# Feed-forward with a packed half tile and a divided down projection; cross-attention with a later wait for ones and keys in pieces

### Which function is being tuned?

```python
# B, T, D = 32, 56, 256; SK = 1500; F, E, R = 704, 8, 16
x = _layernorm(x + attn(x))
scores = einsum('bhqd,bhkd->bhqk', qh, kh) / sqrt(16)
scores = where(ki <= qi + (Sk - Sq), scores, -10000.0)
x = _layernorm(x + softmax(scores) @ v)

logits = xf @ gate_w.T
top_w, top_i = top_k(logits, 2)
w_full[row, top_i] = softmax(top_w)
base1, base3 = xf @ w1.T, xf @ w3.T
for e in range(8):
    h1 = base1 + xf @ A1[e].T @ B1[e].T * 2
    h3 = base3 + xf @ A3[e].T @ B3[e].T * 2
    act = silu(h1) * h3
    acc += w_full[:, e] * (act @ w2.T + act @ A2[e].T @ B2[e].T * 2)
x = _layernorm(x + acc)
```

### What was edited?

Feed-forward: for the last tile (64 real rows) the w1 and w3 products are written to the lower and the upper 64 partitions of one bank, and silu, gated, the low-rank product and the down projection use 64 partitions for it. The down projection is issued group by group, two groups at the seam and two after the first tile of the next chunk; the banks alternate by group; residual and normalisation follow group by group at the end. Cross-attention: TensorE and ScalarE await the ones later; keys are loaded in three pieces for each half; the feed-forward's weights are loaded between the batches, and the queue's loop is written out.

```diff
-def load_keys(nc, a, n, par, k):
-    nc.sync.dma_start(a["cT"][:, par, k, :], a["ctxT"][bass.ds(n, 1), k * P:(k + 1) * P, :]
+def load_keys(nc, a, n, par, k, u):
+    nc.sync.dma_start(a["cT"][:, par, k, u * UN:(u + 1) * UN],
+                      a["ctxT"][bass.ds(n, 1), k * P:(k + 1) * P, u * UN:(u + 1) * UN]
                       .rearrange("a p s -> p (a s)")).then_inc(a["s_cT"][par][k], 16)
...
                     for k in range(KD):
-                        sp.wait_ge(s_ma, i * 4 * HR + (par - 2) * 2 * HR + (k + 1) * HR)
-                        load_keys(nc, a, n, par, k)
-
-                with sp.Fori(1, GR) as i:
+                        for u in range(NU):
+                            sp.wait_ge(s_ma, i * 4 * HR + (par - 2) * 2 * HR + (k + 1) * HR - 2 * (NU - 1 - u))
+                            load_keys(nc, a, n, par, k, u)
+
+                for i in range(1, GR):
                     for par in range(2):
                         batch(i, par)
-                load_feed_forward(nc, a)
+                    load_feed_forward(nc, a, i)
...
-                        pe.wait_ge(s_cT[npar][k], (i + q // (2 * HR)) * 16 + 16)
+                        pe.wait_ge(s_cT[npar][k], (i + q // (2 * HR) + 1) * 16 * NU)
...
-                pe.wait_ge(s_one, 3)
                 pe.wait_ge(s_sel, 3)
                 for h in range(LEAD, HR):
                     if h == MU[1]:
                         turn_max(-1, 1, h)
                     for j in range(PG):
                         maxima_scores(-1, 1, h, j)
+                pe.wait_ge(s_one, 3)
                 body(0, True, False)
...
                         for h in range(HR):
+                            if (first, par, h) == (True, 1, LAG):
+                                act.wait_ge(s_one, 1)
...
-                act.wait_ge(s_one, 1)
...
+    if i == 2:
...
+    if i == 3:
+        nc.sync.dma_start(a["w13"][:], a["w13T"].rearrange("v (k p) n -> p v k n", p=P)).then_inc(a["s_w1"], 16)
+    if 4 <= i < 8:
...
+    if i == 8:
+        nc.sync.dma_start(a["w2"][:, 0:NF - 1, :], a["w2T"][0:(NF - 1) * P, :].rearrange("(k p) n -> p k n", p=P)
+                          ).then_inc(a["s_w2"], 16)
+        nc.sync.dma_start(a["w2"][P // 2:P, NF - 1, :], a["w2T"][(NF - 1) * P:F, :]).then_inc(a["s_w2"], 16)
...
+        LF, HALF = NF - 1, slice(P // 2, P)
...
+                    if f == LF:
+
+                        for k in range(KD):
+                            for v in range(2):
+                                nc.tensor.matmul(ps[v * P // 2:(v + 1) * P // 2, 2 * (f % 2), 0:CT],
+                                                 w13[:, v, k, f * P:f * P + P // 2], xT[:, c % 2, k, :, :, 0:T],
+                                                 start=(k == 0), stop=False, skip_group_check=True)
+                        return
...
-                        last = nc.tensor.matmul(ps[:, 2 * (f % 2) + v, 0:CT], b13[:, v, f * P:(f + 1) * P],
+                        o = ps[:, 2 * (f % 2) + v, 0:CT] if f < LF else ps[v * P // 2:(v + 1) * P // 2, 2 * (f % 2), 0:CT]
+                        last = nc.tensor.matmul(o, b13[:, v, f * P:(f + 1) * P if f < LF else f * P + P // 2],
                                                 um[:, c % 2, slot, v, :], start=False, stop=True,
                                                 skip_group_check=True)
...
-                def down(c):
...
+                def down(c, gg):
+                    if gg == 0:
+                        pe.wait_ge(s_ac, (c + 1) * NF)
+                        if c < NCH - 1:
+                            pe.wait_ge(s_mc, (c + 2) * NX)
+                    if gg >= 2:
+
+                        pe.wait_ge(s_y, c * CG + gg - 1)
+                    for f in range(NF + 1):
+                        if f == NF and gg == 0:
+                            pe.wait_ge(s_ts, c + 1)
+                        rows = HALF if f == LF else slice(0, P)
+                        for par in range(2):
+                            cols = slice((2 * gg + par) * T, (2 * gg + par + 1) * T)
+                            last = nc.tensor.matmul(
+                                ps[SLOT * par:SLOT * par + T, PB + gg % 2, gg // 2 * D:(gg // 2 + 1) * D],
+                                acc[rows, f, cols] if f < NF else ts[:, cols],
+                                w2[rows, f, :] if f < NF else b2[:],
+                                start=(f == 0), stop=(f == NF), skip_group_check=True)
+                    last.then_inc(s_o, 1)
...
                         experts(c, f, 1)
+                        if f == 0 and c > 0:
+                            down(c - 1, 2)
+                            down(c - 1, 3)
...
                     low_rank(c, NF - 1)
-                    down(c)
+                    down(c, 0)
+                    down(c, 1)
+                down(NCH - 1, 2)
+                down(NCH - 1, 3)
...
                         gated(c, f, 1)
+                        if c > 0 and f == 0:
+                            residual(c - 1, 2)
+                            residual(c - 1, 3)
...
                     low_masks(c)
-                for n in range(5):
-                    finish(NCH - 1, n)
+                    residual(c, 0)
+                    if c < NCH - 1:
+                        residual(c, 1)
+                moments(NCH - 1, 0)
+                variance(NCH - 1, 0)
+                for gg in range(1, CG):
+                    residual(NCH - 1, gg)
+                    moments(NCH - 1, gg)
+                    variance(NCH - 1, gg)
+                    apply(NCH - 1, gg - 1)
+                apply(NCH - 1, CG - 1)
```

More of the change, by code:

```diff
@@ L182, in _ @@
                     for k in range(KD):
-                        load_keys(nc, a, n, n, k)
+                        for u in range(NU):
+                            load_keys(nc, a, n, n, k, u)
                     load_natural(nc, a, n, n)
@@ L1000, in step, with load_feed_forward @@
     return c * NS + ORDER.index((f, slot))
[L1003 to L1011, removed]
-        nc.sync.dma_start(a["a2"][:, f, :, :], a["a2T"][f * P:(f + 1) * P, :, 0:R]).then_inc(a["s_w2"], 16)
-    for e in range(E):
-        nc.sync.dma_start(a["b2"][e * R:(e + 1) * R, :],
-                     a["b2T"][e // 4, e % 4 * 32:e % 4 * 32 + R, :]).then_inc(a["s_w2"], 16)
+def load_feed_forward(nc, a, i):
+    if i == 2:
+        nc.sync.dma_start(a["gate"][:], a["gateT"].rearrange("(k p) n -> p k n", p=P)).then_inc(a["s_w0"], 16)
+        nc.sync.dma_start(a["a13"][:], a["a13T"].rearrange("v (k p) n -> p v k n", p=P)).then_inc(a["s_w0"], 16)
+    if i == 3:
+        nc.sync.dma_start(a["w13"][:], a["w13T"].rearrange("v (k p) n -> p v k n", p=P)).then_inc(a["s_w1"], 16)
+    if 4 <= i < 8:
+        for e in range(2 * i - 8, 2 * i - 6):
+            nc.sync.dma_start(a["b13"][e * R:(e + 1) * R, :, :], a["b13T"][R:2 * R, :, e, :]).then_inc(a["s_w1"], 16)
+    if i == 8:
+        nc.sync.dma_start(a["w2"][:, 0:NF - 1, :], a["w2T"][0:(NF - 1) * P, :].rearrange("(k p) n -> p k n", p=P)
+                          ).then_inc(a["s_w2"], 16)
+        nc.sync.dma_start(a["w2"][P // 2:P, NF - 1, :], a["w2T"][(NF - 1) * P:F, :]).then_inc(a["s_w2"], 16)
+    if 6 <= i < 5 + NF:
+        f = i - 6
+        nc.sync.dma_start(a["a2"][:, f, :, :], a["a2T"][f * P:(f + 1) * P, :, 0:R]).then_inc(a["s_w2"], 16)
+    if i == 5 + NF:
+        nc.sync.dma_start(a["a2"][P // 2:P, NF - 1, :, :], a["a2T"][(NF - 1) * P:F, :, 0:R]).then_inc(a["s_w2"], 16)
+    if i >= GR - 4:
+        for e in range(2 * (i - GR + 4), 2 * (i - GR + 5)):
+            nc.sync.dma_start(a["b2"][e * R:(e + 1) * R, :],
+                              a["b2T"][e // 4, e % 4 * 32:e % 4 * 32 + R, :]).then_inc(a["s_w2"], 16)
@@ L1178, in low_rank @@
                             pe.wait_ge(s_tm, 2 * c)
-                        nc.tensor.matmul(ps[:, TB + slot, 0:CT], a2[:, f, :, :].rearrange("p e r -> p (e r)"),
-                                         wt[:, n % RING, :], start=(f == 0), stop=(f == NF - 1),
+                        rows = slice(0, P) if f < LF else HALF
+                        nc.tensor.matmul(ps[:, TB + slot, 0:CT], a2[rows, f, :, :].rearrange("p e r -> p (e r)"),
+                                         wt[rows, n % RING, :], start=(f == 0), stop=(f == NF - 1),
@@ L1228, in _ @@
                         experts(c, f, 1)
+                        if f == 0 and c > 0:
+                            down(c - 1, 2)
+                            down(c - 1, 3)
                         if c == 0 and f == 1:
-                            pe.wait_ge(s_w2, 16 * (1 + NF + E))
+                            pe.wait_ge(s_w2, 16 * (2 + NF + E))
                         if f > 0:
@@ L1292, in gate_up @@
                         act.wait_ge(s_pg, n - 2)
-                    nc.scalar.activation(si[:, n % 3, :], ps[:, 2 * (f % 2), 0:CT], ACT.Silu).then_inc(s_si, 1)
+                    rows, come = (slice(0, P), slice(0, P)) if f < LF else (HALF, slice(0, P // 2))
```

(16 more changed lines are left out.)

### Where does the old version spend its time?

The page is one execution under the profiler, slowest core; times in us unless marked ns, Lnnn a source line. Parts: engine busy times, 40 slices in busy tenths (PEclk is TensorE's granted clock), DMA queues, the critical chain, the costliest instruction groups (busy, mean ns, idle before and its releaser), DMA issues. The chain is left out here.

```text
span 1225.2 us, 52841 instructions
## 1 busy us (share of the span) xinstructions
PE 1158.7 (95%) x23164; PEld 835.4 (68%) x23164; DVE 795.3 (65%) x2090; ACT 538.9 (44%) x764; POOL 383.8 (31%) x773
## 2 busy tenths in 40 slices
PE   6999699999999999999999999999897999999997
PEld 2566377887878888877888878878684545555543
DVE  3698477888878878878888888878642221414133
ACT  2455055555555555555555555555452221302110
POOL 3575423222322322322132232223101342524352
PEclk9999599999999999999999999999897999999999
DMA  8400034544434444443444444444700000000000
GB/s 239 136 2 2 1 114 126 144 131 127 142 118 141 137 135 132 132 140 113 146 144 123 138 131 143 131 131 138 163 10 1 1 1 1 16 1 10 6 8 23
DMA packets 72959, 112.61 MB, mean 92 GB/s; under 512 B 8876, under 2 KB 63404, under 8 KB 72748
## 3 DMA queue, kind: packets, MB, share of 16 engines
q1 hardware_dynamic: 72748, 109.39, 30.1%
HBM read 107.55 MB, written 1.84 MB: 89 GB/s over the span
## 5 line engine op out<-in xcount | busy, mean ns | idle before, releaser
L827 DVE TENSOR_REDUCE mx<-ps 112x1 f32<-112x500 f32 (+1 forms) x768 | 487.5, 656 | 149.2 <-PE ps L709 142.9
L948 ACT ACTIVATE probsT<-ps 125x1008 f32<-125x1008 f32 (+1 forms) x384 | 376.3, 980 | 339.4 <-PE ps L752 339.4
L709 PE MATMUL ps<-ctxT,qbd 32*112 32x500 f32 x1536 | 454.2, 637 | 9.4 <-POOL ctx_ones L676 8.5
L739 PE MATMUL ps<-qbd,ctxT 32*125 32x112 f32 x6144 | 440.7, 280 | 0.3 <-issue 0.3
L739 PEld LDWEIGHTS ps<-qbd,ctxT 32*125 32x125 f32 x6144 | 370.1, 184 | 2.5 <-issue 1.6
L772 PE MATMUL ps<-probsT,ctx_ones 125*32 125x56 f32 x12288 | 234.2, 216 | 13.7 <-issue 13.7
L772 PEld LDWEIGHTS ps<-probsT,ctx_ones 125*32 125x32 f32 x12288 | 175.6, 110 | 104.8 <-issue 104.4
L752 PE MATMUL ps<-mT,sel_masked 32*125 32x504 f32 (+1 forms) x768 | 181.3, 463 | 1.6 <-issue 1.4
L709 PEld LDWEIGHTS ps<-ctxT,qbd 32*112 32x112 f32 x1536 | 131.1, 173 | 51.1 <-DVE mx L827 11.2
L632 POOL TENSOR_TENSOR nm_split<-nm,unit 112x4 fp32r<-112x4 f32 x64 | 13.3, 208 | 479.2 <-DVE nm L838 479.2
L1387 DVE TENSOR_TENSOR gated<-silu,ps 128x448 f32<-128x448 f32 x48 | 29.7, 619 | 181.0 <-ACT silu L1293 181.0
(11 more groups left out here) (132 smaller groups left out, 1017.2 us busy)
## 6 DMA issues: line engine op xcount, KB each, us to landing
ctxT<-in_ctxT SPq DMA_DIRECT2D x64, 750.0 KB, 8.4
ctxN<-in_ctx SPq DMA_DIRECT2D x32, 1500.0 KB
xT<-in_xT SPq DMA_DIRECT2D x4, 448.0 KB, 7.2
X<-in_x SPq DMA_DIRECT2D x2, 896.0 KB
out<-out_rows SPq DMA_DIRECT2D x32, 56.0 KB
w<-in_w13T SPq DMA_DIRECT2D x1, 1536.0 KB, 7.6
b<-in_b13T SPq DMA_DIRECT2D x8, 96.0 KB, 8.0
w<-in_w2T SPq DMA_DIRECT2D x1, 768.0 KB, 8.8
```

Source lines behind the costliest of these rows:

```text
L709: nc.tensor.matmul(ps[0:PR, bank, 0:UN], qbd[rows, npar, k, :, :].rearrange("p h n -> p (h n)"), cT[rows, npar, k, u * UN:(u + 1) * UN], s ...
L739: nc.tensor.matmul(ps[0:KT, 2 * (h % 2) + j, o + t * PR:o + (t + 1) * PR], cT[rows, par, k, at:at + KT], qbd[rows, par, k, :, :].rearrange ...
L827: nc.vector.reduce_max(mx[:, p, u:u + 1], ps[0:PR, bank, 0:free], AX.X).then_inc(s_mx, 1)
L948: nc.scalar.activation(pT[:, h % 6, :, 0:cols], ps[0:KT, bank:bank + 2, 0:cols], ACT.Exp).then_inc(s_ex, 1)
```

### What were the times without the change?

| what | before |
|---|---|
| time, median of 3 | 1223.09 us |
| the profiled execution, its own time | 1227.04 us |
| its span | 1225.2 us |
| PE busy | 1158.7 us (95%) |
| PE weight loads | 835.4 us (68%) |
| DVE busy | 795.3 us (65%) |
| ACT busy | 538.9 us (44%) |
| POOL busy | 383.8 us (31%) |
| mean DMA rate over the span | 92 GB/s |
| span from 230 to 920 us (cross-attention): PE, DVE busy | 676.81, 545.38 of 690 us |
| span from 1100 to 1160 us (feed-forward): PE, DVE, POOL busy | 59.24, 19.28, 23.64 of 60 us |
| span from 1160 to 1226 us (end of the feed-forward): PE busy | 54.16 of 66 us |

### Faster or slower?

The kernel now needs 2.8% less time.

The changed kernel takes 1189.60 us (median of 4 runs, 1187.74 to 1191.62), against 1222.21 us before (4 runs): a ratio of 0.9719, 95% interval 0.9697 to 0.9741, some 34 us less by the ratio (the two medians lie 32.6 us apart). The traced execution of the kernel before was one of its slow ones (1227.04 us), so the two traces differ by a little more, 35.4 us. The forecast was 1200 us, 1192 to 1211; the kernel became faster than the range allows.

What follows compares the result with a forecast made beforehand. The prediction took TensorE, 95% busy, to bound the kernel at all three changed places. Its terms, 10.5 + 4 + 2.6 + 6 = 23 us saved, gave 1200 us, range 1192 to 1211.

Steps and rivals of the forecast that it cites:

- Priced at zero: Cross-attention loads: keys in three pieces and spread weight loads change nothing, 0 us, since no wait for a transfer shows.
- opening claim: All three changed places: TensorE is 95% busy over the span, nearly all its idle time at starts and ends of stages.
- The half tile: Feed-forward's last hidden tile: packed, it costs 3.0 us instead of 6.0; 12 us over four chunks, 10.5 counted.
- The seam: Feed-forward chunk starts: two down projection groups fill TensorE's wait for the gated product in three chunks, saving 4 us.
- The end: After the last down matmul: only the last group's normalisation chain is left, 2.7 us by estimate, saving 2.6 us.
- The start of cross-attention: First score matmul, at 134.98 behind GpSimd's fill of ones: can start with the first two queries at 128.6, saving 6 us.
- The rival of the forecast: Cross-attention: key pieces among weight loads arrive late, cost 1 us in each of 30 batches, 1230 us; chance of slower 0.03.

### Why was the prediction wrong?

The direction was right and the time, 1189.6 us, lay below the range, 1192 to 1211; two terms were wrong, on opposite sides, and the larger decided.

**Priced at zero: keys loaded in three pieces and weight loads spread over the stage, "no wait for a transfer shows". This step failed, and it is the main cause of the measured outcome.** With these two changes alone the kernel took 1208.75 us against 1224.89, a ratio of 0.9872 (0.9850 to 0.9894), 16 of the 34 us. The stretch from the first score matmul to the last transposes of cross-attention fell by them from 786.5 to 768.2 us, and in the whole change to 768.8. No data came late; instructions did. TensorE stood still for 15.4 us in that stretch for nothing that the profile names ("issue" in its waits: 13.7, 1.4 and 0.3 us), of which 1.6 us are left, and the low clock that began in its longest gap, of 4.54 us, cost another 1.9 us once it ran again. The page before the change had the line: 13.7 us of "issue" ahead of the products of the probabilities with the values, the largest wait of TensorE there. The forecast looked for waits for a DMA and passed over it; with it, its opening claim fails that nearly all idle time of TensorE lies at the starts and ends of stages, as 13 of the 66 us lay between 230 and 920 us, in the middle of cross-attention.

Two things tie the idle time to late fetches of instructions behind bulk transfers. Each of its thirteen gaps of 0.4 us and more ended 2.3 to 3.0 us after the start of an instruction packet, for nine of them that packet came 6.9 to 8.9 us after the one before, where 4.4 us is the median, and in the kernel before no packet of that stretch came as late without a gap behind it. And gaps went away with changes to bulk transfers alone. Two of the thirteen stood in the 20 us in which all weights of the feed-forward were loaded at once, and eleven smaller ones elsewhere. With the weights spread alone the kernel took 1216.3 us, the two were gone and seven small ones were left; with the keys in pieces alone it took 1214.8 us, two small ones were left and the two of the burst stayed, at 1.01 and 2.89 us; with the pieces requested no earlier than the whole it took 1217.0 us and five were left. One small gap, of 0.6 to 1.2 us ahead of the last transposes, stands in every run with no bulk transfer near it and has another cause. What is inferred is the way in which a fetch is held up. The Trainium skill ("DMA: Bandwidth & Descriptors", on queues, rings and completion order) states that a DMA engine serves its queues in turn and drains a packet of several descriptors, 9 to 17 as a rule, from one before it goes to the next. By that rule a fetch behind key rows of 6000 bytes waits, by estimate, about three times as long as behind rows of 2000, and these runs agree in direction, with 0.319 and 0.110 us for one record; no run shows the order of service on an engine.

**The half tile: the last hidden tile, of 64 real rows, packed into one bank: "12 us over four chunks, of which I count 10.5".** The size was off: about 3 us (the changed kernel with this tile computed in full took 295.2 us for the feed-forward instead of 292.4; 5 us by the ratios of the times). Its first half held: two halves of the partitions run side by side, and the packed base took 1.55 us instead of 3.01. Left out was that the change also cuts the operands of the low-rank and the down product to 64 rows. That saves nothing there (the last low-rank products of a chunk took 1.70 us with 64 rows, 1.59 with 128), and costs: a group of the down projection grew by 0.28 us (the first of a chunk from 3.07 to 3.35), sixteen times, 4.5 us. With 128 rows there, the added weight rows zero, a group went back to 3.07 us, the feed-forward to 286.4 us and the kernel to 1186.3 us, so that packing was worth 8.8 us and the 64 row operands gave 5.9 of them back; 1.4 of the 5.9 lie outside the groups. The Trainium skill ("TensorEngine Tiling (Array Packing)", on key properties) states that changing the tiling mode, as against the tile, drains TensorE; this trace agrees: in the changed kernel's timeline, the weight loads (PEld) stand behind 0.39 us of idle time where the row count falls to 64 and again where it returns to 128:

```profile
1173.67 0.18 PEld L1222 LDWEIGHTS ps<-w,acc 64*56 64x56 f32 x4 [0.39 <-issue]
1174.24 0.18 PEld L1222 LDWEIGHTS ps<-b,t_sum 128*56 128x56 f32 x4 [0.39 <-issue]
```

**The seam: two groups of the down projection fill TensorE's wait for the gated product at a chunk's start, "4 us".** Right in cause, a little small. TensorE had waited 1.64 us for the gated product at each of three seams because nothing lay between the experts and the next base; two groups of the down projection now lie there, and 1.7 us went at each, 5.1 us.

**The end: one group's normalisation behind the last matmul instead of four, "2.6 us saved".** Right: 8.1 us from the last matmul to the end became 5.0, 3.1 us less.

**The start of cross-attention: the scores no longer wait for the fill of ones, "6 us".** Right: the first score matmul moved from 134.98 to 128.61, 0.85 us after GpSimd began on the queries (0.7 in the forecast).

**The sum.** Forecast 10.5 + 4 + 2.6 + 6 + 0 = 23 us; measured in the two traces 3 + 5.1 + 3.1 + 6.4 + 17.7 = 35.3 us, where their spans differ by 35.4. Of the 17.7 us, 15.7 are idle time and low clock as above, and 2.0 are not traced. The rival of the forecast, pieces that arrive late and make it slower, did not come: no score matmul waits for keys in any run.

### What carries over to other kernels?

Read the idle time that is put down to "issue" on the engine that bounds the kernel before saying that transfers cost nothing. In this kernel TensorE runs a long unrolled program and lives on a stream of instruction fetches, one every 4.4 us, and bulk loads in rows of 6000 bytes (750 KB at once), or all weights in one burst, went with late fetches although no data was awaited. Loading in smaller pieces and spreading the burst over the stage before it took most of that idle time away. When a tile is packed into half of the partitions of the result, try the products that contract over it at 128 rows first, with zeros in the weights: here cutting the rows saved no time, and each group with a change of the row count took 0.28 us more.

### What did the runs show of the hardware that was not expected?

- TensorE stopped for 4.54 us in the middle of a run of like matmuls, at the end of 20 us in which the DMA engines were 78% busy with weights (201 GB/s); the queue that brings instructions moved only 2.98 MB in the whole execution. It is not the rate alone: with the keys in pieces and the same burst (202 GB/s) the gaps were 0.80 and 0.71 us.
- A gap of 2.13 us (weights spread alone, at 540 us) was followed by 3.4 us at the lower clock, one of 2.89 us (keys in pieces alone) by 6.4 us; in one of 4.54 us the clock fell 1.5 us after its start and stayed low for 6.8 us; gaps of 1.35 and 1.41 us were followed by none. So a gap can cost more than its length.
- The packed base and the down product show the same rate: two matmuls that write different halves of the partitions take the time of one (1.55 us for eight of 448 columns, 3.01 us over the full width).
- A switch between 128 and 64 rows of the stationary operand cost 0.28 us, there and back, in a group of 28 matmuls that takes 3.0 us, nearly as much as three of its matmuls.
